# Reordering the engines' work in the attention part of a gated cross-attention and expert layer

## What was changed

In the attention part the order of the work on each engine is redone. All eight context blocks are rotated by GpSimd (four buffers instead of three) and added by VectorE; the first two come ahead of the sines, and the loads are reordered to match. The last chunk of a group is added ahead of the second half's cosines of the next head. At the fourth head VectorE mixes the sine additions with the first maxima, the next query's low part comes later, and half of the next head's second query is computed ahead of the fourth score. The products m of the last two heads use the query banks. ScalarE begins with a square root, and the gates' tanh comes later. In the experts' part the list load is issued after unit load 4 and not after 1.

```diff
-        kv_rot = context.enter_context(nc.sbuf_tensor("kv_rot", [LP, 3, LC, DC], F32))
+        kv_rot = context.enter_context(nc.sbuf_tensor("kv_rot", [LP, 4, LC, DC], F32))
...
-        kv_bank = [bank_b[1], bank_b[2], bank_b[1], bank_b[2], bank_q[1], bank_m, bank_q[1], bank_m]
+        kv_bank = [bank_b[1], bank_b[2], bank_b[1], bank_b[2], bank_b[1], bank_b[2], bank_q[1], bank_q[1]]
+
+        def m_bank(h):
+            return bank_q[h - (H - 2)] if h >= H - 2 else bank_m
...
-            sp.dma_start(cos_q[:], io["cos_q"]).then_inc(const_loaded, 16)
-            sp.dma_start(sin_q[:], io["sin_q"]).then_inc(const_loaded, 16)
-            load_gm(0)
-            load_qc(1)
+            sp.dma_start(sin_k[:], io["sin_k"]).then_inc(table_loaded, 16)
             sp.dma_start(cos_k[:], io["cos_k"]).then_inc(table_loaded, 16)
-            sp.dma_start(sin_k[:], io["sin_k"]).then_inc(table_loaded, 16)
             for i in range(2):
-                at = slice(i * B * LC // 2, (i + 1) * B * LC // 2)
+                at = slice(KV_EARLY * LC, B * LC) if i else slice(0, KV_EARLY * LC)
                 sp.dma_start(kvr[:, at, :], io["ctx"][:, at, :]).then_inc(kv_loaded[i], 16)
+                if i == 0:
+                    load_qc(1)
+                    sp.dma_start(cos_q[:], io["cos_q"]).then_inc(const_loaded, 16)
+                    sp.dma_start(sin_q[:], io["sin_q"]).then_inc(const_loaded, 16)
+                    load_gm(0)
...
             low_part(0)
+            pool.wait_ge(table_loaded, 32)
+            for b in range(KV_EARLY):
+                rotate_context(b)
             low_part(1)
...
+            act.wait_ge(eps_ready, 1)
+            nc.scalar.activation(tanh_gate[:], eps_col[:], ACT.Sqrt).then_inc(sqrt_loaded, 1)
+            deviation(slice(0, 4))
...
# VectorE, per head
                 for i in range(QC):
                     cosine_part(h, 0, i)
+                if h == 0:
+                    q_low(0, 1)
+                if j and k == 0:
+                    accumulate(j - 1, NT - 1)
                 for i in range(QC):
                     cosine_part(h, 1, i)
                     add_sine(h, 0, i)
-                if j and k == 0:
-                    accumulate(j - 1, NT - 1)
-                for i in range(QC):
-                    add_sine(h, 1, i)
-                if h + 1 < H:
+                if k < HQ - 1:
+                    for i in range(QC):
+                        add_sine(h, 1, i)
                     q_low(h + 1, 0)
-                    if k < HQ - 1:
-                        q_low(h + 1, 1)
...
-                    if h == 0:
-                        dve.wait_ge(table_loaded, 32)
-                        rotate_context(0)
-                        rotate_context(1)
+                    if j == 0:
+                        add_context(2 * k)
+                        add_context(2 * k + 1)
...
-                for hh in range(3):
-                    row_max(j, 0, hh)
+                row_max(j, 0, 0)
+                add_sine(h, 1, 0)
                 if j == 0:
                     kv_low(6)
+                row_max(j, 0, 1)
+                add_sine(h, 1, 1)
...
+                invert_sum(j, 0, 0)
+                row_max(j, 0, 2)
+                add_sine(h, 1, 2)
+                invert_sum(j, 0, 1)
+                invert_sum(j, 0, 2)
+                if h + 1 < H:
+                    q_low(h + 1, 0)
+                    m_low(h)
...
# TensorE, fourth head of a group
+                if h + 1 == H:
+                    m_product(h - 1)
+                    m_product(h)
                 if j == 0:
-                    turn_context(4)
-                    pe.wait_ge(g_ready, h + 1)
-                    turn_context(5)
-                if h + 1 == H:
-                    m_product(h)
+                    turn_context(6)
...
                 scores(j, 0, 1)
+                if j == 0:
+                    pe.wait_ge(kvT_ready, 7)
+                    turn_context(7)
+                if h + 1 < H:
+                    m_product(h)
                 pe.wait_ge(cosine_ready, 2 * QC * h + 2 * QC)
                 scores(j, 0, 2)
-                if j == 0:
-                    pe.wait_ge(kvT_ready, 5)
-                    turn_context(6)
-                    pe.wait_ge(kvT_ready, 6)
-                    turn_context(7)
                 score_query(h, 0)
                 score_query(h, 1)
+                if h + 1 < H:
+                    if j == 0:
+                        pe.wait_ge(kvT_ready, 8)
+                    q_head(h + 1, 1, range(0, 2))
                 pe.wait_ge(u_ready, 2 * h + 1)
                 scores(j, 0, 3)
...
# experts, SyncE
-                    if u == 1:
+                    if u == 4:
                         sp.wait_ge(list_stored, 16 * NT * w + 16 * NT)
```

More of the change, by code:

```diff
@@ L101, in build_attention @@
         context = ExitStack()
-        kv_rot = context.enter_context(nc.sbuf_tensor("kv_rot", [LP, 3, LC, DC], F32))
+        kv_rot = context.enter_context(nc.sbuf_tensor("kv_rot", [LP, 4, LC, DC], F32))
         context.close()
-        probs = sb("probs", [S, HQ, L])
+        probs = sb("probs", [S, HQ, QC * DC])
         cos_k = sb("cos_k", [LP, LC, DC])
@@ L130, in build_attention @@
         tanh_ready = sem("tanh_ready")
+        sqrt_loaded = sem("sqrt_loaded")
         xT_done = sem("xT_done")
@@ L135, in build_attention @@
         rot_pool = sem("rot_pool")
-        rot_dve = sem("rot_dve")
         kvr_ready = sem("kvr_ready")
@@ L191, in wait_xn @@
                 engine.wait_ge(xn_dve, t // 2 + 1)
-        KV_DVE = 2
+        KV_EARLY = 2
         block = ctx.enter_context(nc.Block())
@@ L248, in rotate_context @@
                 at = slice(LC * b, LC * (b + 1))
[L249 to L253, removed]
+                pool.wait_ge(kv_loaded[0 if b < KV_EARLY else 1], 16)
+                if b >= 4:
+                    pool.wait_ge(kvr_ready, b - 3)
+                rot = kv_rot[:, b % 4]
                 pool.tensor_tensor(rot[:, :, 0:half], kvr[:, at, half:DC], sin_k[:, :, 0:half], ALU.mult).then_inc(rot_pool, 1)
                 pool.tensor_tensor(rot[:, :, half:DC], kvr[:, at, 0:half], sin_k[:, :, half:DC], ALU.mult).then_inc(rot_pool, 1)
-                pool.wait_ge(rot_pool, 3 * n + 2)
+                pool.wait_ge(rot_pool, 3 * b + 2)
                 pool.tensor_tensor(kvr[:, at, :], kvr[:, at, :], cos_k[:], ALU.mult).then_inc(rot_pool, 1)
@@ L266, in _ @@
                 sine(h)
-                if h + 2 < H:
-                    low_part(h + 2)
-                if h == 0:
[L270 to L278, removed]
+                if k < HQ - 1:
+                    if h + 2 < H:
+                        low_part(h + 2)
+                    if j == 0:
+                        rotate_context(KV_EARLY + 2 * k)
+                        rotate_context(KV_EARLY + 2 * k + 1)
+                    continue
+                for b in range(B):
+                    for hh in range(HQ):
+                        pool.wait_ge(inv_ready, HQ * (B * j + b) + hh + 1)
+                        pool.tensor_tensor(probs[:, hh, 0:L], probs[:, hh, 0:L], rinv[:, hh:hh + 1].to_broadcast([S, L]), ALU.mult).then_inc(prob_ready, 1)
+                    if b == 4 and h + 2 < H:
+                        low_part(h + 2)
         @block.scalar
@@ L282, in _, with wq_high @@
             act.dma_start(ident[:], io["ident"]).then_inc(ident_loaded, 16)
+            act.dma_start(wq_raw[:, 0], io["wq"][0]).then_inc(wqc_loaded[0], 16)
+            act.dma_start(wc_raw[:, 0], io["wc"][0]).then_inc(wqc_loaded[0], 16)
             act.dma_start(gate_col[:], io["g_xattn"].partition_broadcast(P)).then_inc(gate_loaded, 16)
             act.dma_start(ffn_gate[:], io["g_ffn"].partition_broadcast(P)).then_inc(gate_loaded, 16)
-            act.dma_start(wq_raw[:, 0], io["wq"][0]).then_inc(wqc_loaded[0], 16)
-            act.dma_start(wc_raw[:, 0], io["wc"][0]).then_inc(wqc_loaded[0], 16)
-            def w_high(h):
+            def wq_high(h):
                 s = h % 2
@@ L293, in w_high, with wc_high @@
                 nc.scalar.activation(wq_hi[:, s], wq_raw[:, s], ACT.Copy).then_inc(w_hi_ready, 1)
+            def wc_high(h):
+                s = h % 2
                 nc.scalar.activation(wc_hi[:, s], wc_raw[:, s], ACT.Copy).then_inc(w_hi_ready, 1)
+            def w_high(h):
+                wq_high(h)
+                wc_high(h)
             def deviation(half):
@@ L319, in q_high, with swap @@
                 nc.scalar.activation(qhk_hi[:, c, :], bank_q[c][:, 0:TC], ACT.Copy).then_inc(q_hi_ready, 1)
-            def swap(h):
+            def swap(h, c):
                 half = P // 2
-                for c in range(2):
-                    for i in range(QC):
[L325 to L331, removed]
+                for i in range(QC):
+                    n = QC * (2 * h + c) + i
+                    act.wait_ge(lat_done, n + 1)
+                    if h:
```

(175 more changed lines are left out.)

## What the kernel has to compute

```python
x = x + tanh(g_xattn) * xattn(layernorm(x), ctx)
x = x + tanh(g_ffn) * ffn(layernorm(x))

# xattn
q_hk = (hidden_q @ Wq.T).reshape(B, S, H, K)
q_big = rope(einsum('bshk,hkq->bshq', q_hk, w_kc_q))
kv_r = rope(kv_c)
q_r = einsum('bshq,hqr->bhsr', q_big, W_qr)
k_r = einsum('bld,hdr->bhlr', kv_r, W_kr)
attn = softmax(einsum('bhsr,bhlr->bhsl', q_r, k_r))
ctx_c = einsum('bhsl,bld->bhsd', attn, kv_r)
ctx = einsum('bhsd,hkd->bhsk', ctx_c, w_kc_kv) -> (B, S, H*K)
return ctx @ Wo.T

# ffn: top 4 of 8 experts by softmax(x @ router_w), normalized as gates
h1 = silu(x @ w1[e]); h2 = silu(h1 @ w2[e]); out += gate[e] * (h2 @ w3[e])
```

## Where the time went without the edit

| | |
|---|---|
| median of three runs | 1347.98 us (1346.36 to 1348.64) |
| profiled execution | 1344.91 us, span 1343.1 us |
| TensorE busy | 1243.9 us, 93% |
| VectorE, ScalarE, GpSimd busy | 689.6, 654.9, 449.3 us |
| span 0 to 35 us: TensorE / GpSimd busy, granted clock | 17.86 / 7.79 us, 0.91 |
| span 35 to 70 us: TensorE / GpSimd busy, granted clock | 31.08 / 25.80 us, 0.89 |
| span 520 to 1343 us: TensorE busy, granted clock | 783.69 us, 0.96 |

### One profiled run, no edit

How to read it: one execution, slowest core, us unless ns; L and a number is a source line. 1 busy time by engine, 2 the same in 40 slices (tenths; PEclk the granted TensorE clock), 3 DMA queues, 4 the chain that set the end, 5 groups by cost and what they waited for, 6 DMA issues and landing times.

```text
span 1343.1 us, 17262 instructions
## 1 busy us (share of the span) xinstructions
PE 1243.9 (93%) x5761; PEld 1040.5 (77%) x5762; DVE 689.6 (51%) x1204; ACT 654.9 (49%) x1245; POOL 449.3 (33%) x417
## 2 busy tenths in 40 slices
PE   4878989898989898975999999999999999999997
PEld 4666867686768776864787888989989888898885
DVE  4886747764776476654332433434434343343332
ACT  4565637663766366622433444445444444444432
POOL 1783426542654255414031121311213112131031
PEclk9898989998999898975999999999999999999998
DMA  5110001000200010035364355563546534555243
GB/s 192 39 45 28 1 24 59 28 1 10 74 28 1 1 41 0 1 119 173 122 126 119 102 110 126 131 154 105 131 122 132 141 103 108 125 133 151 77 131 55
DMA packets 51260, 113.16 MB, mean 84 GB/s; under 512 B 12548, under 2 KB 19710, under 8 KB 51208
## 3 DMA queue, kind: packets, MB, share of 16 engines
q1 hardware_dynamic: 40984, 94.06, 25.3%
q0 software_dynamic: 9504, 17.90, 7.1%
q10 hardware_dynamic: 720, 0.53, 0.1%
HBM read 98.24 MB, written 14.29 MB: 84 GB/s over the span
## 4 chain that ended last, share of the span: by engine, by line
PE 53%; DVE 1%; DMA 1%; issue 0%; POOL 0%; SPq 0%; ACT 0%; POOLq 0%; DVEq 0%; ACTq 0%
PE bank_h L34 12%; PE bank_h L36 12%; PE bank_h L35 12%; PE bank_y L34 5%; PE bank_y L36 4%; PE bank_y L35 4%; PE bank_t L1383 1%; PE bank_t L1353 1%; PE bank_h L1360 0%; SPq L1046 0%; DMA xg<-xn_rows,idx_next 0%; PE bank_t L1390 0%; DMA iota<-in_iota 0%; POOL xg L1094 0%; POOL out_x L1113 0%
## 5 line engine op out<-in xcount | busy, mean ns | idle before, releaser
L1325 DVE TENSOR_TENSOR h_lo<-h_full,h_hi 128x512 fp32r<-128x512 f32 x128 | 88.7, 693 | 355.3 <-ACT h_hi L1164 355.3
L1163 ACT ACTIVATE h_full<-bank_h 128x512 f32<-128x512 f32 x128 | 76.6, 598 | 268.5 <-PE bank_h L36 268.5
L36 PE MATMUL bank_h<-h_hi,w_lo 128*128 128x512 f32 (+1 forms) x512 | 193.6, 378 | 0.0
L34 PE MATMUL bank_h<-h_hi,w_hi 128*128 128x512 f32 (+1 forms) x512 | 193.4, 378 | 0.0
L35 PE MATMUL bank_h<-h_lo,w_hi 128*128 128x512 f32 (+1 forms) x512 | 192.3, 376 | 0.0
L1243 DVE TENSOR_TENSOR w_lo<-raw,w_hi 128x1024 fp32r<-128x1024 f32 x128 | 155.6, 1226 | 31.6 <-ACT w_hi L1138 31.6
L1113 POOL DMA_INDIRECT out_x<-y_sb,idx x32 | 50.6, 1580 | 304.1 <-ACT y_sb L1176 300.3
L278 POOL TENSOR_TENSOR probs<-probs,rinv 112x375 f32<-112x375 f32 x128 | 103.6, 812 | 140.7 <-DVE rinv L526 140.7
L244 POOL TENSOR_TENSOR turned<-turned,sin_q 128x448 f32<-128x448 f32 x96 | 121.8, 1292 | 77.5 <-ACT turned L331 77.5
L1138 ACT ACTIVATE w_hi<-raw 128x1024 fp32r<-128x1024 f32 x132 | 138.3, 1063 | 13.9 <-DMA raw<-in_units 13.9
L1094 POOL DMA_INDIRECT xg<-xn_rows,idx_next x36 | 37.2, 1035 | 240.9 <-DVE idx_next L1271 218.4
(11 more groups left out here) (236 smaller groups left out, 2628.2 us busy)
## 6 DMA issues: line engine op xcount, KB each, us to landing
raw<-in_units SPq DMA_DIRECT2D x132, 512.0 KB, 3.7
wo<-in_wo SPq DMA_DIRECT2D x16, 256.0 KB, 2.9
wq_raw<-in_wq SPq DMA_DIRECT2D x15, 256.0 KB, 3.1
wc_raw<-in_wc SPq DMA_DIRECT2D x15, 192.0 KB, 3.4
out_x<-acc SPq DMA_DIRECT2D x1, 1792.0 KB, 11.3
xn_rows<-xn SPq DMA_DIRECT2D x1, 1792.0 KB, 14.8
acc<-in_x SPq DMA_DIRECT2D x3, 512.0 KB, 6.7
wqr<-in_wqr SPq DMA_DIRECT2D x16, 96.0 KB, 2.3
```

The costliest lines, as they stand in the source:

```text
L34: mm(out, lhs_hi, rhs_hi, start=first, stop=False)
L36: return mm(out, lhs_lo, rhs_hi, start=False, stop=last)
L1163: nc.scalar.activation(h_full[:, m % 2, :], bank_h[m % 3][:, :], ACT.Silu)
L1325: v.tensor_tensor(h_lo[m // FK][:, m % FK, 0:CAP], h_full[:, m % 2, 0:CAP], h_hi[m // FK][:, m % FK, 0:CAP].bitcast(F32), ALU.subtract).th ...
```

## Timing with the edit

The edit saved 2.9% of the run time.

The kernel after takes 1308.24 us, median of four runs (1306.34 to 1308.71), against 1347.17 us for the kernel before in the same set of runs. The ratio is 0.9709 (95% interval 0.9692 to 0.9725), 38.9 us less.

A forecast was written before the change was run, and what follows sets the result against it. The prediction took TensorE to bound the kernel, with gains from its standing still or running at half speed: 27 us of waits including the chunk, plus 6 for clock, minus 7 for new waits, 26 us less, 1322 us, range 1306 to 1340.

The forecast's parts named there:

- the last chunk of each group: Attention's three group changes: the late chunk addition holds TensorE 13.3 us; added earlier, about 2 stays and 11 are gained.
- the clock: Matmuls after long waits: about nine slowed per wait, some seven waits, up to 12 us, of which 6 counted as gain.
- The other waits: Attention: waits of 6.1, 5.3, 3.9 and 3.4 us should each nearly go; 16 of 18.7 us taken as gain.
- 7 us of new ones: Attention: 7 us set against the gains for new waits behind the rearranged orders.
- moving the rotation: Attention: rotation on GpSimd helps the 6.1 us context low part wait and the 3.9 us wait nearly go.
- the query work put ahead of the waiting score: Attention: half of the next head's query ahead of the waiting score helps remove waits; no size of its own.
- The banks of their own for the last two heads: Attention, heads 14 and 15: own banks help remove waits, among them 3.4 us for the last head's matrix.
- Moving all rotation to GpSimd: Attention: two more rotations on GpSimd ahead of the first sines, where it is mostly idle, priced at zero.
- the later list load: Experts' part: the list load moves, but the list is wanted several layers later; nothing expected.
- The forecast slower case: Attention: late query tables and sines, additions between maxima hold the softmax; waits return plus 6 us, 1354 us; slower 0.07.

## Afterwards

### Why the time fell by more than the sum

**The main cause, the last chunk of each group, was named rightly and sized too low.** VectorE added a group's last output chunk behind three cosine products and three sine additions of the second half of the next head, and the next head's query, which needs the chunk's bank, waited 4.4 us at each of three group changes. Moved ahead of them, that one addition took the kernel before from 1348.34 (in that set of runs) to 1326.01 us; put back behind them in the kernel after, it took 1308.24 to 1326.81 us. That is half of the 38.9 us. The forecast kept 2 of the 13.3 us of waiting and gained 11; nothing of it stayed, since in the kernel after VectorE starts the first of these additions at 174.94 us, ahead of the matmuls for the next head's matrix g at 176.65 us and of the query behind them.

**The term that was mis-sized most is the clock.** The forecast allowed up to 12 us for matmuls at the lower clock behind long waits (about nine of them, 1.8 us, behind each of seven) and counted 6, without a reason for the halving. The trace gives 12.7 us, the fall of TensorE's busy time from 1243.9 to 1231.2 us with equal instruction counts. The three group changes alone hold 7.0 of them, 1.9 to 2.6 us each, so the price for one wait was nearly right and the halving was the miss. There the granted clock was 0.84 before and is 1.00 after, that is, some matmuls ran at 1.2 GHz and all now run at 2.4 GHz; what TensorE did before the clock fell was to stand still for 4.4 us. With each of the three waits filled by 20 matmuls whose results nobody reads, the chunk as late as ever, the granted clock there was 1.00 and the kernel took 1339.44 us against 1348.34 us, 8.9 us less. The Trainium skill, "TensorE: Matmul & The Clock Gate", section "HAM oscillation — how this bites in real kernels", says of another kernel that a wait for data between runs of matmuls drops the clock and the next run starts cold; this case's trace agrees, with starts 0.37 us apart behind the empty wait and 0.20 us behind the filled one. That the other 5.7 of the 12.7 us are clock as well follows from the busy times and was not tried alone.

**The other waits: 16 of 18.7 us were to go, with 7 us of new ones; the sum came near by other waits than those named.** The waits for two score queries' low parts (5.3 us) and for the last head's matrix g (3.4 us) went, 8.5 of 8.7 us. The second head's wait for a bank (3.9 us) and that for the context's low part (6.1 us) left their places too, but in the same first group waits of 3.8, 3.2 and 3.2 us for the context's low parts and rotated blocks took theirs. So the step that failed is that moving the rotation would free these 10 us: 10.2 us of the same kind stand in the kernel after. (In two further traces with the first group of the kernel before, 7.3 us stand for the 3.9, so up to 3 us may have been gained.) Of the two changes named for the score queries, the query work put ahead of the waiting score does not pay: taken back alone it left the time at 1307.57 us. VectorE's sine additions among the maxima pay little: with them ahead of the maxima again the kernel took 1310.52 us, and 1309.07 us with the query work taken back as well; in the traces the four stretches that hold these orders took 330.7 and 330.2 us against 328.8 us. The banks of their own for the last two heads were not tried alone; the wait of 3.4 us is gone with them. All changes of waits together, gained and new, make 24.8 us by the trace, where the forecast had 27 less 7, or 20. Without the chunk they make 11.5 us against 9, and 3.6 of the 11.5 lie ahead of the second head, for which the forecast had no term. That the two came out so near is luck.

**Moving all rotation to GpSimd was priced at zero; no run took it alone, so its price stays open.** GpSimd's busy time in the first 35 us rose from 7.79 to 16.59 us, and setup and first group together still became 6.6 us shorter. In these two traces all of that lies ahead of the second head: 3.6 us of waits, the rest busy time at a granted clock of 0.96 instead of 0.89. A part of it the forecast overlooked, ScalarE's square root put first. Before, a table load of 1.28 us at 9.61 us stood between the rows' variance and its square root, which started 1.4 us after the variance was there; after, the load lies at 3.49 us, ahead of the data, and the square root starts at once. TensorE's first wait fell from 12.2 to 10.3 us. This was not tried alone either.

**That the later list load gains nothing fits the times.** The experts take 701.60 us before and 702.30 us after. The 823 us that the forecast called theirs, from 520 us to the end, also hold the last 67 us of attention and the routing.

**The forecast slower case did not come.** Sine additions between the maxima were to hold the softmax; with them ahead of the maxima again the kernel took 1310.52 us, no faster than the 1308.24 us. In sum 27 + 6 - 7 = 26 us stood against 38.9, and the measured time lies 2 us above the low end of the range that was given (1306 to 1340), which held it only just: the clock gave twice what was counted, and no chunk wait was left.

### What to carry to other kernels

Where the engine that bounds a kernel waits for a bank, look at what stands ahead of the freeing instruction in the other engine's fixed order; here one 0.68 us addition behind 4.5 us of other work (183.28 to 187.80 us in one of the places) cost some 20 us in three places. Moved ahead, it fell into time in which VectorE waited for another engine. Price such a wait with the slow matmuls behind it, read from the timeline: 4.4 us of standing still cost 6.3 to 7.0 us each. A part of a change that makes a wait vanish from the list is not worth that wait until it has been taken back alone. Where the total hides an effect, compare the touched stretches one by one: here one order lost 1.7 us in the first group and gained 1.0 to 1.5 us in each of the others.

### What was not expected

Matmuls that nobody needs, put into the three waits for the late chunk, made the kernel 8.9 us faster (1339.44 against 1348.34 us): the granted clock there was 1.00 instead of 0.84.

Whether a shorter wait costs clock differs from one to the next: on TensorE's timeline the score behind a 2.65 us wait at 248 us of the kernel before still ran at the higher clock:

```profile
248.26 0.42 PE L34 MATMUL bank_b<-kvT_hi,u_hi 128*112 128x376 f32 x1 [2.65 <-DVE u_lo L518]
248.52 0.34 PE L35 MATMUL bank_b<-kvT_lo,u_hi 128*112 128x376 f32 x1
248.70 0.34 PE L36 MATMUL bank_b<-kvT_hi,u_lo 128*112 128x376 f32 x1
```

In the kernel after with VectorE's sine additions put ahead of the maxima again and the early query work taken back, the same score behind a 2.03 us wait slowed down while it ran:

```profile
233.30 0.43 PE L34 MATMUL bank_b<-kvT_hi,u_hi 128*112 128x376 f32 x1 [2.03 <-DVE u_lo L525]
233.56 0.40 PE L35 MATMUL bank_b<-kvT_lo,u_hi 128*112 128x376 f32 x1
233.76 0.52 PE L36 MATMUL bank_b<-kvT_hi,u_lo 128*112 128x376 f32 x1
```

Here the length of the wait alone did not tell.
